# Raw weights laid under another values buffer, Wv's remainder in four pieces, and two loads requeued

### What does this kernel compute?

```python
q, k_new, v_new = x @ wq, x @ wk, x @ wv                 # x is layer-normalised, [16,112,512]
k = concatenate([ctx, k_new]); v = concatenate([ctx, v_new])   # 487 keys
out = softmax(q @ k.T / sqrt(512)) @ v @ wo
x = x + tanh(g_xattn) * out
x = x + tanh(g_ffn) * ffn(layernorm(x))                  # 512 -> 1408 -> 512, quantised
```

### Which lines change?

`wraw` becomes five buffers. Raw Wq and Wk (`wraw0` to `wraw3`, 4,096 bytes each) lie over the values' high parts of u = 0 and u = 1. Raw Wv (`wraw4`, 8,192 bytes) lies over the value remainders of u = 1; the remainders of u = 0 have no weight over them. GpSimd's first values so wait for the first two remainders counted by `pw_lo`, those of u = 1 and everyone else for all of them, now 4 + DC = 8. VectorE writes Wv's remainder in four pieces (one for each of its DC = 4 rows of 512) between its shares of the fresh keys. The load of u = 1's first values is issued ahead of one feed-forward weight, that of the next group's keys ahead of another.

```diff
-        wraw = sb("wraw", [P, 3, DC * D], fp32, start)
+        wraw = [sb(f"wraw{n}", [P, DC * D // 2], fp32, start) for n in range(4)]
+        sb("skip_v0_lo", [P, 4, D], fp32, start)
+        wraw.append(sb("wraw4", [P, DC * D], fp32, start))
...
             load_k(0, 1)
+            load_v(0, 1)
             load_w(1)
-            load_v(0, 1)
+            load_k(1, 0)
             load_w(2)
-
-            load_k(1, 0)
             load_v(1, 0)
...
                 if g == 0:
-                    eng.wait_ge(pw_lo, 5)
+                    eng.wait_ge(pw_lo, 2 if u == 0 else 4 + DC)
... ScalarE: v(g, u) waits for 4 + DC; order of the start
-            for j in range(4, 6):
+            for j in range(4, 8):
                 qk(0, j)
             std_of(2)
-            for j in range(6, 8):
-                qk(0, j)
-                normalise(2, j - 6)
+            for u in range(2):
+                normalise(2, u)
... VectorE
+            def wv_row(c):
+                weight(4, slice(c, c + 1))
...
-            weight(4)
+            wv_row(0)
             qk(0, 4)
+            wv_row(1)
+            wv_row(2)
+            qk(0, 5)
+            wv_row(3)
+            magnitudes(0)
+            qk(0, 6)
             stats(2)
-            qk(0, 5)
-            magnitudes(0)
+            qk(0, 7)
             scale_shift(2)
-            qk(0, 6)
-            qk(0, 7)
             magnitudes(1)
... TensorE
             def v(g, u):
                 if g == 0:
-                    pe.wait_ge(pw_lo, 5)
+                    pe.wait_ge(pw_lo, 4 + DC)
```

More of the change, by code:

```diff
@@ L197, in raw @@
         def raw(n):
-            i, e = PW[n]
-            w = e.stop - e.start
-            return wraw[:, i, DC * e.start:DC * e.stop].rearrange("p (c e) -> p c e", e=w)
+            e = PW[n][1]
+            return wraw[n][:, :].rearrange("p (c e) -> p c e", e=e.stop - e.start)
         def cols(n, u):
@@ L563, in v @@
                 if g == 0:
-                    act.wait_ge(pw_lo, 5)
+                    act.wait_ge(pw_lo, 4 + DC)
                 else:
@@ L892, in first_wq_lo, with weight @@
                 V.tensor_tensor(wsp[0][LO][:, c, e], raw(n)[:, c, :], fr(wsp[0][HI][:, c, e]), ALU.subtract).then_inc(pw_lo, 1)
-            def weight(n):
+            def weight(n, rows=slice(0, DC)):
                 dve.wait_ge(pw_hi, n - 1)
                 w, e = wsp[PW[n][0]], PW[n][1]
-                V.tensor_tensor(w[LO][:, :, e], raw(n), fr(w[HI][:, :, e]), ALU.subtract).then_inc(pw_lo, 1)
+                V.tensor_tensor(w[LO][:, rows, e], raw(n)[:, rows, :], fr(w[HI][:, rows, e]), ALU.subtract).then_inc(pw_lo, 1)
+            def wv_row(c):
+                weight(4, slice(c, c + 1))
             def first_q(n, i):
```

### What did one profiled run look like?

How to read it: one execution, slowest core, us unless ns; L and a number is a source line. 1 busy time by engine, 2 the same in 40 slices (tenths; PEclk the granted TensorE clock), 3 DMA queues, 4 the chain that set the end, 5 groups by cost and what they waited for, 6 DMA issues and landing times.

```text
span 388.8 us, 5776 instructions
## 1 busy us (share of the span) xinstructions
PE 378.6 (97%) x1916; PEld 278.3 (72%) x1927; DVE 232.3 (60%) x480; ACT 206.5 (53%) x318; POOL 210.7 (54%) x155
## 2 busy tenths in 40 slices
PE   6999999999999999999999999999999999999996
PEld 5898867898878897778887778888664444444454
DVE  5796475344645322543112433678899788989875
ACT  3544454325453367575556454465754765564653
POOL 4448999881699953699845790002232244244121
PEclk9999999999999999999999999999999999999999
DMA  6956796874677851674865486657323344645532
GB/s 208 350 222 208 281 280 214 280 255 151 181 237 264 286 193 42 227 239 125 292 209 212 145 278 214 215 210 259 54 35 76 83 80 105 108 99 109 117 100 81
DMA packets 44412, 71.20 MB, mean 183 GB/s; under 512 B 27364, under 2 KB 27620, under 8 KB 44132
## 3 DMA queue, kind: packets, MB, share of 16 engines
q1 hardware_dynamic: 44132, 70.43, 58.8%
q10 hardware_dynamic: 256, 0.46, 0.3%
HBM read 57.38 MB, written 7.34 MB: 166 GB/s over the span
## 4 chain that ended last, share of the span: by engine, by line
PE 67%; POOL 12%; DVE 8%; DMA 6%; ACT 3%; issue 3%; SPq 0%; DVEq 0%; ACTq 0%; POOLq 0%
PE bank L1225 57%; POOL v_lo L467 5%; PE bank L1465 4%; POOL kT_lo L453 3%; POOL v_hi L465 2%; DVE hid L1095 2%; DMA ffn_raw<-wffn 2%; DMA vraw<-ctx 2%; PE bank L1333 2%; POOL kT_hi L451 1%; DMA wraw<-wqT 1%; DVE wk_lo L897 1%; PE bank L1315 1%; PE bank L1235 1%; ACT hid L754 1%
## 5 line engine op out<-in xcount | busy, mean ns | idle before, releaser
L1225 PE MATMUL bank<-ffn_ternary,xqT 128*128 128x512 bf16 (+1 forms) x330 | 68.6, 361 | 1.1 <-DVE hid L1095 0.8
L1225 PEld LDWEIGHTS bank<-ffn_ternary,xqT 128*128 128x128 bf16 x336 | 32.2, 98 | 37.2 <-issue 4.6
L467 POOL TENSOR_TENSOR v_lo<-vraw,v_hi 125x1536 fp32r<-125x1536 f32 x16 | 56.1, 3507 | 1.3
L496 POOL TENSOR_SCALAR hq<-hid 128x768 bf16<-128x768 f32 (+1 forms) x26 | 19.9, 777 | 59.9 <-ACT hid L760 59.9
L453 POOL TENSOR_TENSOR kT_lo<-kraw,kT_hi 128x1500 fp32r<-128x1500 f32 x16 | 50.2, 3137 | 1.3
L754 ACT ACTIVATE hid<-bank,xdq 128x512 f32<-128x512 f32 (+1 forms) x42 | 25.9, 642 | 31.7 <-PE bank L1225 31.5
L451 POOL TENSOR_SCALAR kT_hi<-kraw 128x1500 fp32r<-128x1500 f32 x16 | 23.1, 1445 | 33.5 <-PE bank L1225 30.1
L465 POOL TENSOR_SCALAR v_hi<-vraw 125x1536 fp32r<-125x1536 f32 x16 | 23.7, 1482 | 18.3 <-PE bank L1225 8.2
L485 POOL TENSOR_SCALAR xc<-xc,xmul 128x512 f32<-128x512 f32 x14 | 9.7, 692 | 42.7 <-DVE xmul L1089 42.7
L1465 PE MATMUL bank<-ffn_ternary,hqT 128*128 128x512 bf16 x138 | 32.2, 379 | 0.3
L1095 DVE SCALAR_TENSOR_TENSOR hid<-bank,xdq,hid 128x512 f32<-128x512 f32 (+1 forms) x42 | 28.6, 699 | 5.1 <-ACT hid L754 5.0
(11 more groups left out here) (162 smaller groups left out, 934.3 us busy)
## 6 DMA issues: line engine op xcount, KB each, us to landing
ffn_raw<-wffn SPq DMA_DIRECT2D x24, 704.0 KB, 5.3
vraw<-ctx SPq DMA_DIRECT2D x16, 768.0 KB, 4.7
kraw<-ctxT SPq DMA_DIRECT2D x16, 750.0 KB, 5.5
ot<-o_dram SPq DMA_DIRECT2D x14, 256.0 KB, 3.1
x<-x SPq DMA_DIRECT2D x7, 512.0 KB, 4.6
out<-yb SPq DMA_DIRECT2D x13, 256.0 KB, 2.2
xb<-x SPq DMA_DIRECT2D x14, 224.0 KB, 4.9
o_dram<-ob SPq DMA_DIRECT2D x14, 224.0 KB, 4.9
```

Source lines behind the costliest of these rows:

```text
L467: eng.tensor_tensor(vv[LO][0:CK, u, 0:3, :], vraw[0:CK, :, :], fr(vv[HI][0:CK, u, 0:3, :]), ALU.subtract).then_inc(v_split[u], 1)
L496: eng.tensor_scalar(hq[:, u, a], hid[:, u, a], -MAGIC, 1.0, ALU.add, ALU.mult).then_inc(hq_ok[u], 1)
L1225: ins = nc.tensor.matmul(dst, a, b, start=(n == 0), stop=(n == len(pairs) - 1))
```

### How long did it take before?

| what | us |
|---|---|
| median of three runs | 390.31 |
| the profiled execution, its own time | 390.8 |
| its span in the trace | 388.8 |
| TensorE matmul busy | 378.6 (97%) |
| VectorE busy | 232.3 (60%) |
| ScalarE busy | 206.5 (53%) |
| GpSimd busy | 210.7 (54%) |
| first load of `vraw` issued at | 9.62 |
| first split of `vraw` on GpSimd starts at | 26.24 |
| fresh keys on TensorE start at | 22.47 |
| first fresh values on TensorE start at | 32.32 |
| first scores on TensorE start at | 35.11 |

### Faster or slower?

Run time went up by 1.1%.

The changed kernel takes 395.05 us, the median of six runs (391.77 to 396.97), against 390.38 us for the kernel before, timed with it (389.28 to 391.35). The ratio is 1.0113, with a 95% interval of 1.0068 to 1.0158: slower by 1.13%, or 4.4 us. The profiled execution took 395.18 us, with a span of 392.9 us.

A forecast was written before the change was run, and what follows sets the result against it. TensorE was taken to run nearly without a gap from 22.5 us, so its remaining waits bound the gain at 1.1 us. The sum was 390.3 + 2.6 (new stall) - 1.1 (old waits) = 391.8 us, range 389.3 to 394.3.

The forecast's parts named there:

- a stall of TensorE of 2.6 us: TensorE waiting for Wv's last piece and the fresh keys VectorE handles after it; 2.6 us, weighed from two courses.
- 1.1 us of old waits: TensorE's waits in the first groups, 0.6 us for GpSimd and 0.5 us for VectorE; together they bound the gain.
- the wait removed: GpSimd's wait for Wv's remainder before splitting batch 0's values, 5.65 us; the split would start about 2.9 us earlier.
- the case that GpSimd goes first with the next keys: After piece 1, GpSimd precedes VectorE: piece 2 ends near 31.6, piece 3 near 35.3; TensorE stalls 3 to 4.5 us.
- VectorE keeps its turn: The milder course for the four pieces beside GpSimd's work: TensorE stalls about 0.9 us.
- the wait of 0.5 us: TensorE's wait in the first groups for VectorE's remainder of the probabilities; earlier loads would probably remove it.
- GpSimd being ahead: GpSimd's split starting about 2.9 us earlier, with later GpSimd work following; this would remove TensorE's 0.6 us wait.
- the 0.6 us before: TensorE's wait in the first groups for GpSimd's split of the fresh keys, expected to go.

### Why was the prediction wrong?

The kernel before took 390.38 us and the changed one 395.05 us, 1.13% more (0.68 to 1.58%). I forecast 391.8 us, within 389.3 to 394.3, as the sum of a stall of TensorE of 2.6 us and 1.1 us of old waits that would go. The direction was right; the size, 1.5 us, was about a third of what came.

**The main cause.** VectorE's subtraction for Wv's remainder has both inputs in SBUF, and in these traces it does not run beside GpSimd's splits. GpSimd now works from 23.5 to 34.4 us without a gap, and each of the four pieces of 0.68 us got in only at a boundary between two of its instructions, one piece per boundary. The remainder took 9.46 us in pieces against 2.28 us, and ended at 34.96 us instead of 26.08. With the remainder in one piece and VectorE's order as before, the rest of the change kept, the kernel took 391.89 us, 0.15% over the kernel before (-0.16 to 0.46%): by the times 0.98% (0.55% either way) is the cut and the order with it. The profiled runs put it at 2.2 us of the 3.7 us that the change lost between its fresh keys and the fourth batch's scores; in one piece 1.5 us of loss are left there. With GpSimd's split held back until all pieces were written, so that it idled beside them, they took 0.68 us each and TensorE reached its first fresh values without loss. That the whole kernel still took 1.37% more lies behind it, at a stall of 5.1 us for a weight that loads late.

The Trainium skill, page "SBUF — State Buffer", section "Who interferes with whom", says that a VectorE instruction with two SBUF inputs contends with a GpSimd instruction that reads SBUF, that the port pair they share is an exclusive lock, and that issue order decides who blocks. The traces agree: a piece of 0.68 us took 3.29 us where GpSimd had started 0.68 us ahead of it; a GpSimd instruction of 3.14 us took 4.07 us where VectorE had started 0.14 us ahead; and a subtraction with an input in PSUM took 0.38 us as before. Where the two started 0.01 us apart, with the remainder in one piece, VectorE went first and a GpSimd instruction of 1.48 us took 3.64 us.

**What held.** I had said that GpSimd's start was set by the landing of the values at about 23.3 us and not by the wait removed; it started at 23.50 us. The course of the collision was forecast too, for the case that GpSimd goes first with the next keys: piece 2 ended at 31.45 us (31.6 forecast) and piece 3 at 34.96 us (35.3), counting the four from 0.

**The step that failed: the stall of 2.6 us.** I had weighed the course in which GpSimd goes first (3 to 4.5 us) against one in which VectorE keeps its turn (0.9 us). In the three traces with the pieces beside GpSimd's work (the change, the change with the loads in their old order, the change with the reduction moved) one piece passed at each boundary and never two. The stall of the change came to 4.9 us. Up to the first scores TensorE lost, in the profiled run, 2.15 + 0.77 = 2.9 us, 0.3 us above what I took. Of this, 1.3 us is a wait that I had not named: the last fresh keys need a bank that VectorE frees only behind pieces 1 and 2. The other 2.0 us are a term that the forecast left out.

**The term that was missing: the late reduction of the feed-forward weights.** Their raw buffer is single; VectorE reduced weight 0 at 34.89 us instead of 28.58, weight 1 was issued at 36.52 instead of 30.21, and its reduction stands ahead of row maxima and of values in VectorE's order. TensorE lost another 0.9 us at the first probabilities and 1.1 us at the first attention product. With the reduction moved ahead of the second piece these 2.0 us shrank to 0.6 us; with the loads in their old order they stayed at 2.1 us. I had written that earlier loads would probably end the wait of 0.5 us; the weights' loads came later, not earlier. With the reduction moved, the kernel took 0.71% more than before instead of 1.13%. The whole sum in the traces: a stall of 4.9 us, less 1.25 us that came back, makes 3.7 us; with 0.55 us of a later start in this one trace that isn't the change's it makes 4.2 us, and the traces end 4.1 us apart.

**Right by luck: the 1.1 us of old waits.** TensorE's two waits did go, and 1.25 us came back between the first attention product and the fourth batch's scores. But I had expected that from GpSimd being ahead, and it was behind: its fresh keys for the fourth batch were ready at 64.49 us instead of 60.54. TensorE no longer waited because it came there 5.1 us later itself. With the early split alone, in one piece, those fresh keys were ready only 0.14 us earlier and the wait for them was 1.1 us, longer than the 0.6 us before.

**What I had passed over: the requeued loads.** I gave the two loads issued ahead of feed-forward weights no price. On their own, in the kernel before, they cost 0.51% (0.18 to 0.84%): weight 1 behind batch 1's values lands later, its reduction starts at 37.1 us instead of 34.5 us, the next at 44.5 instead of 40.7, and TensorE waits 2.2 us. In the changed kernel they do not explain the loss: with the loads in their old order it stayed, at 1.35% (0.75 to 1.95%).

**What the early split is worth.** The early split alone, in one piece, gave 0.15% less time than before (from 0.42% less to 0.12% more). Its earlier start of about 3 us shrank to 1.3 us at the end of the split, because VectorE's piece then stood between GpSimd's two instructions, and to 0.2 us by the third batch's keys, where the loads between wait in the queue behind feed-forward weights.

Open is how much of the loss of 1% is the cut and how much the new place of the reduction and of the statistics behind it: the two were undone together, and the run that moved the reduction alone leaves 0.5% of uncertainty on its 0.4%. By the traces the direct waits (2.9 us) weigh more than the late reduction (2.0 us, of which moving it took away 1.4 us).

### What carries over to other kernels?

Where two engines take turns, as VectorE and GpSimd did here, a piece waits for the end of the other's instruction: cutting one long instruction into four beside a busy neighbour can cost four waits instead of one. So before moving one engine's work earlier, look at what the other does in that stretch with two SBUF inputs, and leave that uncut or move it out. And when work is pushed back on an engine with a fixed order, follow what stands behind it there: here a reduction that nothing needed soon held a buffer, the next load and, through program order, the attention.

### What did the runs show of the hardware that was not expected?

Who stands still is settled by less than 0.2 us. In the kernel before, Wk's remainder took 4.14 us because GpSimd's subtraction had started 0.09 us ahead of it; with the loads requeued alone VectorE was 0.14 us ahead, took 1.22 us, and GpSimd 4.07 us instead of 3.14:

```profile
17.63 1.22 DVE L896 TENSOR_TENSOR wk_lo<-wraw,wk_hi 128x1024 fp32r<-128x1024 f32 x1
17.77 4.07 POOL L452 TENSOR_TENSOR kT_lo<-kraw,kT_hi 128x1500 fp32r<-128x1500 f32 x1
```

A short stall can cost more than itself. In the kernel with GpSimd's split held back, TensorE stood for 5.1 us and then ran at a lower granted clock (length, busy time of TensorE, its weight load, VectorE, ScalarE and GpSimd, then granted clock, DMA share, GB/s):

```profile
40.50:45.75 5.25, 0.17 (x1) 0.00 (x0) 2.94 (x4) 0.81 (x3) 5.17 (x3) 0.70 0.65 215
45.75:50.00 4.25, 4.25 (x14) 3.49 (x15) 2.28 (x3) 0.96 (x2) 4.17 (x3) 0.57 0.79 271
50.00:54.00 4.00, 4.00 (x24) 3.19 (x23) 2.51 (x6) 1.63 (x4) 1.56 (x2) 1.00 0.85 252
```

Its matmuls started 0.41 us apart instead of 0.22 until about 49.3 us, some 1.8 us lost by the distance between stage starts (the scores' start was 5.71 us behind before's, the next transposes 7.00, after 5.20 ahead of them). After a stall of 2.0 us the clock fell to 1.2 GHz in one profiled run (the change with the reduction moved) and stayed at 2.4 GHz in another (the change with the loads in their old order); after 2.2 us with the loads requeued alone, and after 2.1 us with the remainder in one piece, it stayed too. The runs of the changed kernel show it too: the two with a mean granted clock of 0.996 took 396.04 and 396.97 us, the four with 0.999 or more 391.77 to 395.18 us.
